# Key and query fills from f32r parts, and a new order of TensorE's work within a pair of heads

## The edit

Key and query fills of the loop become three f32r products each: the high weight part by the high and by the low state part, and the low weight part by the high state part. The weights of the next layer are split into parts on GpSimd, a quarter for each item, stored in DRAM and loaded from there; the state is copied twice by ScalarE and its low part is made by GpSimd. The value product writes all 512 columns of the bank at once, and its halves are halves of the sum over keys. Within a pair the keys and the second half of the older value product come in step 0, the queries and the output product in step 1, the value fill in step 2, the first half of the newer value product in step 3; some feed-forward steps move. All 16 moves of a pair share one semaphore.

The head is put in another order: the position weights of layer 0 are loaded first, the terms of the scores are stored while layer 2 of the position keys runs, GpSimd does some of the clears and modulates three of the four sequences. X, WM and CB now lie in buffers of the loop, so the input and the modulation weights are loaded again after the loop. The loads of the feed-forward weights and of the norm's rows of a new layer come an item later.

```diff
-    MOVED = 16 * KT * KT // 2
+    MOVED = 16 * KT * KT
...
-        FILLS_AT[p * KT] += [("k", p + 1), ("q", p + 1)]
-        FILLS_AT[p * KT + 1] += [("v", p + 1)]
-    for n, key in ((17, ("h1", 0)), (18, ("f1", 0)), (19, ("f1", 1)), (21, ("f1", 2)), (22, ("f1", 3)), (23, ("f2", 0)),
-                   (25, ("h", 0)), (26, ("f2", 1))):
+        FILLS_AT[p * KT] += [("k", p + 1)]
+        FILLS_AT[p * KT + 1] += [("q", p + 1)]
+        FILLS_AT[p * KT + 2] += [("v", p + 1)]
+    for n, key in ((17, ("h1", 0)), (18, ("f1", 0)), (18, ("f1", 1)), (19, ("f1", 2)), (21, ("f1", 3)), (22, ("f2", 0)),
+                   (23, ("f2", 1)), (26, ("h", 0))):
...
-    FINISH = {0: 10, 1: 10, 2: 10, 3: 12, 4: 23, 7: 26, 5: 26, 6: 27, 8: 28}
-    AFFINE = {0: 15, 1: 15, 2: 31, 3: 31}
-    RSTD_AT = {11: 0, 27: 1}
+    FINISH = {0: 10, 1: 10, 2: 10, 3: 12, 4: 23, 7: 24, 5: 24, 6: 25, 8: 27}
+    AFFINE = {0: 15, 1: 15, 2: 28, 3: 28}
+    RSTD_AT = {11: 0, 26: 1}
...
 # GpSimd, in each item
+            def split(it):
+                wait_alone(pool, ld_raw, it * 16 + 16)
+                nc.gpsimd.tensor_copy(PARTS[:, 0, :], F[:, 0, :]).then_inc(hi_ok, 1)
+                wait_alone(pool, hi_ok, it + 1)
+                nc.gpsimd.tensor_tensor(PARTS[:, 1, :], F[:, 0, :], PARTS[:, 0, :].bitcast(F32), ALU.subtract).then_inc(lo_ok, 1)
+
+            def low_h(signal, value):
+                wait_alone(pool, signal, value)
+                nc.gpsimd.tensor_tensor(HTS[:, 1, :], HTC[:, :], HTS[:, 0, :].bitcast(F32), ALU.subtract).then_inc(hl_ok, 1)
...
 # ScalarE
                     if q == 0:
+                        take_fill(("k", p + 1), BODY, fills, pairs)
+                    if q == 1:
                         take_vec(p - 3, pairs)
-                        take_fill(("k", p + 1), BODY, fills, pairs)
...
 # TensorE
-                    c = (0 if kind == "q" else HD) + p % PAIRS * P
-                    ins = mm(bank[:, :], WQKV[:, c:c + P], HTC[:, :], start=True, stop=True)
+                    t, c = int(kind == "k"), slice(p % PAIRS * P, p % PAIRS * P + P)
...
+                        mm(bank[:, :], WQK[:, 0, t, c], HTS[:, 0, :], start=True, stop=False)
+                        mm(bank[:, :], WQK[:, 0, t, c], HTS[:, 1, :], start=False, stop=False)
+                        ins = mm(bank[:, :], WQK[:, 1, t, c], HTS[:, 0, :], start=False, stop=True)
...
             def values(p, half, pairs, moves):
-                wait_alone(pe, mv_in[p % 2][half], moves + ((p + 2) // 2 + 1) * MOVED)
                 if half == 0:
+                    wait_alone(pe, mv_in[p % 2], moves + ((p + 2) // 2 + 1) * MOVED)
                     wait_alone(pe, vec_in, pairs + (p + 3))
-                for a in range(KT):
+                for a in range(2 * half, 2 * half + 2):
                     for h in range(2):
                         r = slice(h * DH, (h + 1) * DH)
-                        ins = mm(PVB[r, half * 256:half * 256 + 256], VV[:, p % 4, a, r],
-                                 PT[:, p % 2, 2 * half:2 * half + 2, h, a, :], start=(a == 0), stop=(a == KT - 1))
+                        ins = mm(PVB[r, :], VV[:, p % 4, a, r], PT[:, p % 2, :, h, a, :], start=(a == 0), stop=(a == KT - 1))
...
                     scores(n, steps, loads, pairs)
-                    if q >= 2:
-                        values(p - 2, q - 2, pairs, moves)
                     for key in FILLS_AT[n]:
...
                         part(key, BODY, fills, on_bank)
-                        if key[0] == "v":
-                            if p == 3:
-                                pe.wait_ge(ld_wo, layers + 16)
-                                pe.wait_ge(o_in, it + 2)
-                            output(p - 3, pairs)
+                    if q == 0:
+                        values(p - 3, 1, pairs, moves)
+                    if q == 1:
+                        if p == 3:
+                            pe.wait_ge(ld_wo, outputs)
+                            pe.wait_ge(o_in, it + 2)
+                        output(p - 3, pairs)
+                    if q == 3:
+                        values(p - 2, 0, pairs, moves)
```

More of the change, by code:

```diff
@@ L151, in adaln_block @@
         pr = PR[:, :, :, :].rearrange("p a b c -> p (a b c)")
+        X = VV[:, :, :, :].rearrange("p a b c -> p (a b c)")
+        WM = KR[:, :, :].rearrange("p a b -> p (a b)")[:, 0:6 * D]
+        CB = KS[:, :].rearrange("p (b n) -> p b n", b=B)
+        RAW = F[:, 0, :].rearrange("p (t n) -> p t n", t=2)
+        PARTS = F[:, 1:3, :].bitcast(F32R)
+        RAW0 = tr1[:, S:S + 2 * HD].rearrange("p (t n) -> p t n", t=2)
         WR = tr0.rearrange("p (l n) -> p l n", l=L)
@@ L193, in adaln_block @@
         ld_w = [sem(f"w{i}") for i in range(3)]
-        ld_r = sem("ld_r")
+        ld_r = [sem(f"r{i}") for i in range(2)]
+        ld_raw0, ld_raw, hi_ok, lo_ok, st_w = (sem(n) for n in ("ld_raw0", "ld_raw", "hi_ok", "lo_ok", "st_w"))
+        wh_ok, wl_ok, hh_ok, hl_ok, ca_ok, hx_ok = (sem(n) for n in ("wh_ok", "wl_ok", "hh_ok", "hl_ok", "ca_ok", "hx_ok"))
         ld_kr = [sem(f"kr{i}") for i in range(2)]
@@ L212, in adaln_block @@
         turn_ok = sem("turn_ok")
-        mv_in = [[sem(f"mv{i}{half}_in") for half in "ab"] for i in range(2)]
+        mv_in = [sem(f"mv{i}_in") for i in range(2)]
         act_ok = sem("act_ok")
@@ L249, in _, with load_x @@
             sp.dma_start(CT[:, :], c_d).then_inc(ld_c, 16)
-            sp.dma_start(WM[:, :], wmod_d).then_inc(ld_c, 16)
-            sp.dma_start(X[:, :].rearrange("p (t d) -> p t d", d=D), xt).then_inc(ld_x, 16)
+            sp.dma_start(WM, wmod_d).then_inc(ld_c, 16)
+            sp.dma_start(RT, rt_d).then_inc(ld_rt, 16)
+            sp.dma_start(WR[:, 0, :], wr_d[0]).then_inc(ld_r[0], 16)
+            def load_x():
+                sp.dma_start(X.rearrange("p (t d) -> p t d", d=D), xt).then_inc(ld_x, 16)
+            load_x()
             w_parts = (0, P), (P, 5 * P), (5 * P, HD)
@@ L256, in load_w @@
                 n, m = w_parts[i]
-                sp.dma_start(WQKV[:, :].rearrange("p (t n) -> p t n", t=3)[:, :, n:m],
-                             wqkv_d[l].rearrange("d (t n) -> d t n", t=3)[:, :, n:m]).then_inc(ld_w[i], 16)
+                for part in range(2):
+                    sp.dma_start(WQK[:, part, :, n:m].bitcast(F32), parts_d[l, part, :, :, n:m]).then_inc(ld_w[i], 16)
+                sp.dma_start(WV[:, n:m], wqkv_d[l][:, 2 * HD + n:2 * HD + m]).then_inc(ld_w[i], 16)
             def load_kr(l, p):
@@ L281, in _ @@
                          ).then_inc(ld_k, 16)
[L282 to L285, removed]
+            sp.dma_start(RAW0, wqkv_d[0][:, 0:2 * HD].rearrange("d (t n) -> d t n", t=2)).then_inc(ld_raw0, 16)
+            sp.dma_start(WV[:, :], wqkv_d[0][:, 2 * HD:3 * HD]).then_inc(ld_raw0, 16)
             half = PAIRS // 2
             for l in range(L):
+                if l == 2:
+                    _, k, m = FIRST["c", 0]
+                    sp.wait_ge(bank_in[k], m + 1)
+                    for n, term in enumerate((TERM_HIGH, TERM_LOW)):
+                        sp.dma_start(terms_d.rearrange("l p (h t) s -> t (l p h) s", t=2)[n], term.bitcast(F32)).then_inc(c_out, 16)
+                    load_wo(0)
+                    sp.wait_ge(c_out, 32)
+                    sp.wait_ge(zero_ok, 2)
+                    for p in range(2):
+                        load_terms(0, p)
                 for a in range(0, PAIRS, half):
@@ L297, in _ @@
                         load_kr(0, p)
[L298 to L307, removed]
+            load_ff(0)
+            load_ln(0)
             for i in range(2):
@@ L318, in move, with load_raw, store_parts, load_item @@
                                      TR[QR * i:QR * i + QR, p % 2, j].rearrange("p a t r -> p (a t r)")
-                                     ).then_inc(mv_in[p % 2][i // 2], 16)
-            def load_item(l, it, nl, before={}, after={}):
+                                     ).then_inc(mv_in[p % 2], 16)
+            def load_raw(nl, it, b):
+                cols = bass.ts(b, QUARTER)
+                sp.dma_start(RAW, wqkv_d[nl][:, 0:2 * HD].rearrange("d (t n) -> d t n", t=2)[:, :, cols]).then_inc(ld_raw, 16)
+            def store_parts(nl, it, b):
+                cols = bass.ts(b, QUARTER)
+                wait_alone(sp, lo_ok, it + 1)
+                for part in range(2):
+                    sp.dma_start(parts_d[nl, part][:, :, cols],
+                                 F[:, 1 + part, :].rearrange("p (t n) -> p t n", t=2)).then_inc(st_w, 16)
+            def load_item(l, it, b, nl, next_l, amid={}, after={}):
                 steps = sp.snap(it * STEPS)
@@ L334, in load_item @@
                     move(p - 1)
+                    if p in amid:
+                        amid[p]()
                     wait_alone(sp, score_ok, steps * 2 + (p + 1) * KT * 2)
@@ L338, in load_item @@
                     load_kr(l if p + 3 < PAIRS else nl, (p + 3) % PAIRS)
+                    if p == 0:
```

(147 more changed lines are left out.)

57 lines of the change are left out of this document (35 added, 22 removed).

## What the kernel has to compute

```python
for i in range(L):                                   # L = 4
    q, k, val = jnp.split(h @ W_qkv[i], 3, axis=-1)  # reshaped to (b, s, H, DH)
    kr = (r @ W_r[i]).reshape(s_len, H, DH)
    AC = jnp.einsum('bqhd,bkhd->bhqk', q + u, k)
    BD = jnp.einsum('bqhd,khd->bhqk', q + v, kr)
    prob = jax.nn.softmax((AC + BD) * inv_sqrt_d, axis=-1)
    vec = jnp.einsum('bhqk,bkhd->bqhd', prob, val).reshape(b, s_len, H * DH)
    h = layer_norm(h + vec @ W_o[i], ln1_g[i], ln1_b[i])
    ff = jax.nn.relu(h @ W_ff1[i] + b_ff1[i]) @ W_ff2[i] + b_ff2[i]
    h = layer_norm(ff, ln2_g[i], ln2_b[i])
```

## The kernel as it stood

| what | before |
|---|---|
| median of three runs | 2250.31 us (2244.94 to 2270.26) |
| profiled execution: time, span | 2246.93 us, 2245.1 us |
| busy share of the span: TensorE, VectorE, ScalarE, GpSimd | 92%, 75%, 66%, 54% |
| TensorE busy, 100 to 400 us / 1000 to 1300 us | 287.70 / 286.25 of 300 us, granted clock 1.00 |
| TensorE busy, 1900 to 1950 us (between loop and experts) | 23.02 of 50 us |
| chain that ended last, by engine | TensorE 59%, VectorE 14%, issue 10%, SyncE's queue 9%, ScalarE 4%, DMA 2% |

### One profiled run, no edit

One profiled execution on the slowest core, in us unless ns is written; L12 is line 12 of the kernel. 1 busy time (PEld: TensorE's weight loads), 2 busy tenths in 40 slices (PEclk: granted clock), 3 DMA queues, 4 the chain that ended last, 5 costly groups with the idle time before them and its releaser, 6 DMA issues.

```text
span 2245.1 us, 47093 instructions
## 1 busy us (share of the span) xinstructions
PE 2057.6 (92%) x13206; PEld 1270.0 (57%) x13206; DVE 1678.7 (75%) x2765; ACT 1476.4 (66%) x3375; POOL 1210.9 (54%) x1399
## 2 busy tenths in 40 slices
PE   6899999998999999989999999898999995599888
PEld 2555555555555555655555656565656553366666
DVE  6778787877777878777778787777787872677776
ACT  3677777776767777767777777676776770256554
POOL 1567676766666767666667676666676761000000
PEclk9999999999999999999999999999999997699999
DMA  8577777777777777776777677767676775000000
GB/s 298 139 177 185 175 174 174 177 183 186 178 184 174 172 172 183 178 195 169 187 171 181 164 192 178 192 164 191 164 188 164 192 178 167 0 6 0 5 5 5
DMA packets 152000, 346.06 MB, mean 154 GB/s; under 512 B 38584, under 2 KB 60088, under 8 KB 150720
## 3 DMA queue, kind: packets, MB, share of 16 engines
q1 hardware_dynamic: 151872, 344.92, 62.0%
HBM read 60.34 MB, written 9.70 MB: 31 GB/s over the span
## 4 chain that ended last, share of the span: by engine, by line
PE 59%; DVE 14%; issue 10%; SPq 9%; ACT 4%; DMA 2%; POOL 1%; DVEq 1%; POOLq 0%; ACTq 0%
PE SB L973 15%; PE PVB L986 11%; SPq L317 7%; PE PJ L918 7%; PE PJ L1087 7%; PE SB L1078 4%; DVE MIN L731 4%; PE PJ L922 4%; PE OAC L995 3%; PE PJ L944 3%; PE PJ L936 3%; ACT PR L555 2%; ACT PR L545 2%; DVE Y L715 2%; DVE Z L715 1%
## 5 line engine op out<-in xcount | busy, mean ns | idle before, releaser
L545 ACT ACTIVATE PR<-SB,MIN 128x512 f32<-128x512 f32 x1024 | 695.3, 687 | 462.4 <-DVE MIN L731 461.5
L731 DVE TENSOR_REDUCE MIN<-SB 128x2 f32<-128x1024 f32 x512 | 622.5, 1216 | 314.4 <-PE SB L973 311.7
L426 POOL TENSOR_SCALAR PR<-PR,RC 128x512 f32<-128x512 f32 x770 | 523.7, 693 | 480.7 <-DVE RC L736 480.5
L748 DVE STREAM_TRANSPOSE TR<-PR 128x1024 f32<-128x1024 f32 x514 | 629.7, 1225 | 46.5 <-DMA PT<-TR 34.7
L986 PE MATMUL PVB<-PT,VV 128*64 128x256 f32 x4160 | 510.5, 388 | 24.2 <-DMA PT<-TR 24.1
L986 PEld LDWEIGHTS PVB<-PT,VV 128*64 128x64 f32 x4160 | 280.9, 137 | 231.5 <-issue 122.8
L973 PE MATMUL SB<-KH,QH 64*128 64x512 f32 x1024 | 255.6, 496 | 47.5 <-ACT PR L545 45.9
L918 PE MATMUL PJ<-HTC,WQKV 128*128 128x512 f32 x516 | 257.1, 621 | 13.2 <-DVE F L753 12.4
L973 PEld LDWEIGHTS SB<-KH,QH 64*128 64x128 f32 x1024 | 95.4, 183 | 284.1 <-ACT PR L545 142.5
L570 ACT ACTIVATE PT<-SB,TR 128x512 f32<-128x512 f32 x144 | 101.6, 705 | 163.5 <-PE SB L1078 152.8
L545 ACT ACTIVATION_READ_ACCUMULATOR PR<-SB,MIN 128x1 f32 x1024 | 206.4, 202 | 0.0
(11 more groups left out here) (116 smaller groups left out, 2521.6 us busy)
## 6 DMA issues: line engine op xcount, KB each, us to landing
PT<-TR SPq DMA_DIRECT2D x2064, 128.0 KB, 2.4
KR<-keys_of_positions SPq DMA_DIRECT2D x131, 256.0 KB, 2.7
keys_of_positions<-PT SPq DMA_DIRECT2D x8, 1024.0 KB, 5.6
Y<-H SPq DMA_DIRECT2D x16, 256.0 KB, 2.7
WQKV<-in SPq DMA_DIRECT2D x5, 768.0 KB, 7.6
WQKV<-in SPq DMA_DIRECT2D x5, 576.0 KB, 5.3
TR<-in SPq DMA_DIRECT2D x11, 256.0 KB, 5.4
WO<-in SPq DMA_DIRECT2D x5, 512.0 KB, 5.5
```

The costliest lines, as they stand in the source:

```text
L426: last = nc.gpsimd.tensor_scalar(pr, pr, RC[:, n % 4, h:h + 1], 1.0, ALU.mult, ALU.mult)
L545: nc.scalar.activation(PR[:, n % 4, h, :], SB[n % 2][:, h * 512:h * 512 + 512], ACT.Exp, bias=MIN[:, n % 4, h:h + 1], scale=-1.0, accum_ou ...
L731: v.tensor_reduce(MIN[:, n % 4, :], SB[n % 2][:, :].rearrange("p (h s) -> p h s", h=2), AX_X, ALU.min).then_inc(min_ok, 1)
L748: v.transpose(TR[:, p % 2, :, :, q, :].rearrange("p j a r -> p a j r"), PR[:, n % 4, :, :].rearrange("p h (k j r) -> p (h k) j r", k=KT, r ...
```

## A guess before measuring

The prediction took TensorE's time per pair to bound the loop. Gains of 74 (fills), 19 (waits) and 15 us (head), less 23 us for more score waits, gave 85 us: 2,165 us, range 2,100 to 2,225.

## Measured

New time over old: 1.0436, so slower.

| what | before | after |
|---|---|---|
| median | 2256.76 us (2244.94 to 2270.26, 4 runs) | 2351.38 us (2347.68 to 2353.75, 4 runs) |
| profiled execution: time, span | 2246.93 us, 2245.1 us | 2353.75 us, 2351.9 us |
| busy: TensorE, VectorE, ScalarE, GpSimd | 92%, 75%, 66%, 54% | 88%, 72%, 63%, 55% |
| TensorE busy, 100 to 400 us | 287.70 of 300 us | 271.70 of 300 us |
| first scores of the loop start at | 68.1 us | 54.8 us |

The ratio is 1.0436, with a 95% interval from 1.0391 to 1.0482: slower. The span grew by 106.8 us: 13.3 us were won in the head, 3.3 behind the loop, and 123.4 us were lost in the loop.

A forecast was written before the change was run, and what follows sets the result against it.

The forecast's parts named there:

- TensorE sets the pace: In the loop: TensorE, busy 287.7 of 300 us, is the limit, so its time per pair is what counts.
- The new splitting work on GpSimd is small beside its idle time.: GpSimd in the loop: the added splitting work was given no term in the sum.
- Fills, 74 us: Loop's key and query fills: three reduced-precision products take 0.70 us, not 0.99; 2 x 0.29 us over 128 pairs saves 74 us.
- Half of the waits for moves and for the key eviction gone, 19 us: TensorE's loop waits: later value product and value fill remove about half of 24.1 and 13.5 us, 19 us.
- Head ahead of the loop, 15 us: Before the loop, which starts at 68.1 us: loading one layer's position weights first and fewer clears save some 15 us.
- Value product in half as many instructions, nothing gained: Value product in the loop: as many columns streamed in half as many instructions, given no gain.
- More waits in front of scores, 23 us: Scores in the loop: uneven steps make them wait more for exponentials, adding half of 45.9 us, 23 us lost.
- the strongest way to a slower kernel: Exponentials limit the loop, two 1.14 us waits per pair: 292 us for 45.9, about 2,390 us; slower by over 1% 0.05.
- the wait of 1.14 us: Example wait in the kernel before, taken as one for exponentials; two per pair would make 292 us.
- the rival: The strongest way to a slower kernel: exponentials become the limit, about 2,390 us; slower by over 1% had 0.05.

## Looking back

### Why the prediction was wrong

The prediction gave 2,165 us, faster; the kernel took 2351.38 us.

The main cause: GpSimd became the engine on which a pair's first scores wait. They need the low part of the pair's query, which GpSimd makes by a subtraction in its own queue, behind a scaling of probabilities and behind whatever else the step holds. TensorE's gaps in front of these scores sum to 37.4 us over the loop before and to 104.1 us after. With only that subtraction moved ahead of the scaling, the kernel took 2294.21 us in place of 2351.38 (gaps 23.9 us); with only GpSimd's last scale and shift of an item put back behind the subtraction, 2321.02 (77.0 us); with the subtraction moved, the scale and shift put back, and the feed-forward and its norm put nearly back, 2268.27 (0.6 us), 83 of the 95 us, while the new order, the f32r parts and the splitting all stayed. The kernel before took 2256.76.

Point by point:

- "TensorE sets the pace", from its busy time of 287.7 in 300 us. True in six of the eight pairs of an item, but with little to spare; at the start of the other two the scores already waited for the low query part, 2.4 us in all. In a plain pair the third step's scores were followed by the next pair's after 6.0 us, where the chain through VectorE and GpSimd needs 5.7: 0.3 us to spare. The prediction did not ask how near that chain was. The new order moved the third step's scores from 6.1 to 6.8 us into the pair, and the 5.7 us from there to the next pair became the limit: 12.5 us, where 12.0 us were enough once the subtraction had been moved.
- "The new splitting work on GpSimd is small beside its idle time." This is the step that failed: it weighed GpSimd by its idle time and gave its queue no term in the sum. GpSimd was busy for 54% of the span before and 55% after (199.09 and 191.63 of the 300 us from 100 to 400 us), and its idle time lay in waits for reciprocals, not where the change put the work. Of the 7.7 us of gaps in an undisturbed item, 2.66 (1.28 before) stand behind the scale and shift that the change put earlier, 1.68 behind the norm's step that it put earlier, 1.44 behind the new splitting, and 0.32 and 0.46 in pairs where only the order is new; 1.19 had been 1.15 before. This division is read from the trace; no run left out the splitting alone. The Trainium skill, Perfetto Trace Analysis, section Identifying the Most-Contended Engine, says to optimize the engine of the highest occupancy first, and takes occupancy as the measure for GpSimd. This trace does not agree: in the undisturbed item GpSimd was busy for 77.75 of 116.17 us, less than VectorE with 86.99, TensorE's work had fallen by 0.7 us, and yet waits behind GpSimd's queue made up 5.3 of the 6.4 us by which the item grew. The Trainium skill, PSUM — Partial Sum Buffer, section Engine vs sequencer instructions, says that GpSimd's queue is strictly first in, first out; the trace agrees: the query stood ready at 1393.02 us, and its low part began at 1394.88, behind the scaling.
- Fills, 74 us, from three products of 0.23 us in place of one fill of 0.99 us: mis-sized. The products start 0.34 and 0.23 us apart, and the next group starts 0.33 us after the third; a key fill is 0.90 us, a query fill ahead of the output product 0.80. Two full-precision fills had held TensorE for 1.91 us from their start to the next product's. 1.91 - 1.70 = 0.21 us per pair, 27 us over 128 pairs, and with full-precision fills put back in the new order the kernel lost only 10 us, which is not clear of noise.
- Half of the waits for moves and for the key eviction gone, 19 us: nothing came of it. 24.1 became 24.0 us; the value fill's 13.5 us for a key became 15.8 us for a query. A wait for the output weights was added, 22.6 us, because their load now stands behind a pair's moves in SyncE's queue; it shows in the trace, and no run isolated it.
- Head ahead of the loop, 15 us, from one layer's position weights loaded first and fewer clears: 13.3 us, the size was right. The chain that ends the head now runs through GpSimd's modulation (12.46 us from 23.39 us on); no run took the head apart.
- Value product in half as many instructions, nothing gained: right; 1.95 us a half before, 1.94 after.
- More waits in front of scores, 23 us, and the strongest way to a slower kernel, exponentials as the limit at 2,390 us: the waits came, at the places that the page names by the exponentials, but the exponentials were done 1.6 us or more ahead at these pair starts. The reading was wrong for the kernel before, too: 37.4 of its 45.9 us stood at pair starts with the exponentials done 2.0 us or more ahead, among them the wait of 1.14 us that the prediction took as its example (low query part done 0.33 us ahead). Right sign of the rival, wrong engine; that 2,390 us lies within 2% of the measured time is luck, as it counted 292 us of waits where the trace has 104.1.

What stays open are the items at a layer's start: in the run at 2268.27 us three of them take 122.1 to 122.5 us, against 113.5 to 114.5 before. This takes back the head's gain and more; the trace shows waits for moves and for the output weights there, and no run took them apart.

### What to carry to other kernels

Before TensorE's work is reordered or shortened, list all that its next instruction waits for, and read from the trace how long ahead each was done, less the delay with which a waiting instruction follows its releaser; the smallest of these margins, not the busy shares, bounds the gain, and here it was 0.3 us in a plain pair (0.61 us ahead, less 0.33) and nothing at two pair starts of each item. Work that is added to an engine with much idle time is free only behind what others wait for in its queue. Where a page names a releaser that had ended long before, look at the other semaphores of that instruction.

### What had not been expected of the hardware

A gap of TensorE can cost more than itself. Behind a wait of 6.10 us for the output weights the granted clock was 0.50, the lower of the two levels, and the output product took 2.05 us instead of 1.05, the scores' products 0.63 instead of 0.40. Timeline and windows of the changed kernel:

```profile
1066.12 2.05 PE L1127 MATMUL OAC<-WO,VEC 128*128 128x128 f32 x8 [6.10 <-DMA WO<-in]
1068.10 0.79 PE L1106 MATMUL SB<-KH,QH 64*128 64x512 f32 x2
1068.70 0.63 PE L1106 MATMUL SB<-KH,QL 64*128 64x512 f32 x2
```

```profile
1066.00:1069.00 3.00, 2.88 (x12) 2.58 (x14) 0.00 (x0) 0.62 (x2) 0.83 (x1) 0.50 0.91 299
1072.00:1076.00 4.00, 3.58 (x21) 1.34 (x18) 3.07 (x4) 3.60 (x11) 3.86 (x5) 1.00 0.92 212
```

By 1072 us the clock was full again. A shorter gap did the same in some places and not in others: behind gaps of 2.66 us at an item's start the granted clock was 0.50 from 893.14 to 896.70 us, where the item's first step took 6.84 us, and 1.00 from 1371.56 to 1375.00 us, where it took 3.88. In six of the 15 items after the first, the first step took 5.4 us or more; in the run at 2268.27 us, which has no such gap, none did.
